# Row maxima split on GpSimd and stored by small DMAs; layer 0's attention output kept transposed

### What is the reference?

```python
# layer 0, attention: 16 heads of 16 columns, n = 4, s = 1024
q, k, v = ((x @ W).reshape(n, s, 16, 16) for W in (Wq, Wk, Wv))
attn = jnp.einsum('nqhd,nkhd->nqkh', q, k) * scale
attn = softmax(attn, axis=-2)                     # over k
z = jnp.einsum('nqkh,nkhd->nqhd', attn, v).reshape(n, s, 256)
out = x + jnp.einsum('nqd,de->nqe', z, Wout)
# layer 0, feed-forward: softmax gate over 10, top 2, 8 experts of 256 x 256
# layer 1, attention: 16 query heads share one key and one value head of 16 columns, no Wout
# layer 1, feed-forward: FFT along the columns, a frequency matrix, inverse FFT, bias
x = x + layernorm(part(layernorm(x)))             # for each of the four parts
```

### What does the change do?

The ring of both layers loses the item of maxima: GpSimd splits the columns of maxima, in two pairs of heads, and SyncE stores each piece from 128 partitions by 4 values into one row of `q_stack`; the queries of a score tile are therefore every fourth one. The columns of `v_group` that hold no V are all 1.0, so that the product gives the sums in 16 equal rows per head. Layer 1 keeps its output item. In layer 0 the ring loses it: SyncE packs the rows of z and the rows of sums with five DMAs per half into `z` and two weight buffers, VectorE inverts the sums (128 x 512, in the 16 halves in which a buffer is full), and GpSimd multiplies. In the mixture the transposes of z and ScalarE's copy go, and GpSimd copies the transposed z. Some periods of the SyncE and ScalarE loops of layer 0 are unrolled. `maxima_of_next(r)` is the number of ring items of the first four steps.

```diff
+def turned_z(m):
+    return m.z[:, :, :, :].rearrange("p g t n -> p (g t n)").rearrange("p (k t) -> p k t", t=S)
...
-            pool.memset(m.v_group[:, :, :, :, :], 0.0).then_inc(presets, 1)
-            pool.wait_ge(presets, 1)
-            pool.memset(m.v_group[:, :, :, :, DH:DH + 1], 1.0).then_inc(presets, 1)
+            pool.memset(m.v_group[:, :, :, :, :], 1.0).then_inc(presets, 1)
...
+        z_turned = turned_z(m)
+        sums = [w[:, :, :].rearrange("p c n -> p (c n)") for w in (m.wq0, m.wk0)]
+        Z_ROWS = ((0, 0, DH), (3 * DH, DH, 2 * DH), (7 * DH, 3 * DH, DH))
+        SUM_ROWS = ((DH, 0, 2 * DH), (5 * DH, 2 * DH, 2 * DH))
+        PACKS = 16 * (len(Z_ROWS) + len(SUM_ROWS))
...
-                if s == 2 and 0 <= n - 1 < HALVES:
+                if shared and s == 2 and 0 <= n - 1 < HALVES:
                     out.append((s, "out", None))
-                if s == 5 and 0 <= n + 1 < HALVES:
-                    out.append((s, "max", None))
...
-                if not static or 0 <= n + 1 < HALVES:
-                    nxt = (r + 1) % 2
-                    sp.wait_ge(item_done, start_of(J, r) + max_item(r) + 1)
-                    for side in range(2):
-                        for s in range(PARTS):
-                            row = side * ROW_TILE + ROWS + s
-                            dst = m.q_stack[row:row + 1, (r + 1) % 4, :, :].bitcast(F32)
-                            sp.dma_start(dst.rearrange("o h (t q) -> o (h t) q", q=P),
-                                         max_parts[side * SIDE:(side + 1) * SIDE, nxt, s, :].bitcast(F32)
-                                         ).then_inc(max_loaded[nxt], 16)
+                following = not static or 0 <= n + 1 < HALVES
+                if following:
+                    load_maxima(n, r, 0)
+                if not shared and (not static or 0 <= n - 1 < HALVES):
+                    pack_z(J, r)
+                if following:
+                    load_maxima(n, r, 1)
+            def load_maxima(n, r, pair):
+                nxt = (r + 1) % 2
+                sp.wait_ge(max_split, HPS * (n + 1) + pair + 1)
+                for side in range(2):
+                    for s in range(PARTS):
+                        row = side * ROW_TILE + ROWS + s
+                        dst = m.q_stack[row:row + 1, (r + 1) % 4, pair, :].bitcast(F32)
+                        first = side * SIDE + pair * QT
+                        sp.dma_start(dst.rearrange("o (q t) -> o q t", t=QT),
+                                     max_parts[:, nxt, s, first:first + QT].bitcast(F32)
+                                     ).then_inc(max_loaded[nxt], 16)
+            def pack_z(J, r):
+                old = r - 1
+                par, odd, k = old % 2, old // 2 % 2, J + old // 4
+                sp.wait_ge(zt_ready, PER * J + r)
+                if not odd and not (isinstance(J, int) and k < 1):
+                    sp.wait_ge(z_scaled, 2 * k + par - 1)
+                for at, to, rows in Z_ROWS:
+                    dst = z_turned[odd * GF + to:odd * GF + to + rows, bass.ds(k, 1), par * HQ:(par + 1) * HQ]
+                    sp.dma_start(dst.rearrange("p o q -> p (o q)"), zt[par][at:at + rows, :]).then_inc(z_packed[par], 16)
+                for at, to, rows in SUM_ROWS:
+                    sp.dma_start(sums[par][odd * GF + to:odd * GF + to + rows, :], zt[par][at:at + rows, :]
+                                 ).then_inc(z_packed[par], 16)
...
+            def v_copy(J, g):
+                columns = m.v_group[:, g % 2, :, :, :]
                 if shared:
-                    b = (2 * J + r) // (GROUPS // B)
+                    b = (2 * J + g) // (GROUPS // B)
                     src = m.v[:, bass.ds(b * (GROUPS // B), 1), :, 0:DH].rearrange("p o t (h d) -> p (o t) h d", h=1)
-                    src = src.to_broadcast([P, KT, HG, DH])
+                    src = src.to_broadcast([P, KT, HPS, DH])
+                    heads = columns.rearrange("p t (g j) (a d) -> p t g (j a) d", j=2, d=DH)
+                    for j in range(2):
+                        ins = pool.tensor_copy(heads[:, :, :, 3 * j, :], src)
                 else:
-                    src = m.v[:, bass.ds(2 * J + r, 1), :, :].rearrange("p o t (h d) -> p (o t) h d", h=HG)
-                pool.tensor_copy(m.v_group[:, r % 2, :, :, 0:DH], src).then_inc(v_ready, 1)
+                    src = m.v[:, bass.ds(2 * J + g, 1), :, :].rearrange("p o t (g j d) -> p (o t g) j d", j=2, d=DH)
+                    heads = columns.rearrange("p t (g j) (a d) -> p (t g) (j a) d", j=2, d=DH)
+                    ins = pool.tensor_copy(heads[:, :, 0::3, :], src)
+                ins.then_inc(v_ready, 1)
+            def period(J, r):
+                n = PER * J + r
+                static = isinstance(J, int)
+                following = not static or 0 <= n + 1 < HALVES
+                if following:
+                    split_maxima(J, r, 0)
+                if r % 2 == 0 and (not static or (n >= 2 and n // 2 + 1 < GROUPS)):
+                    pool.wait_ge(pv_done, n * KT)
+                    v_copy(J, r // 2 + 1)
+                if following:
+                    split_maxima(J, r, 1)
+                if not shared and (r - 1) // 2 % 2 == 1 and (not static or 0 <= n - 1 < HALVES):
+                    scale_z(J, r)
+                if not shared and r == HALVES - 2:
+                    pool.wait_ge(z_scaled, GROUPS // B)
+                    nxt["gpsimd"](pool, "early")
+            def split_maxima(J, r, pair):
+                n, par = PER * J + r, (r + 1) % 2
+                if pair == 0:
+                    ge(pool, max_loaded[par], MAX_LOADS * (2 * J + (r + 1) // 2))
+                def of_pair(ap):
+                    return ap.rearrange("p (i h t) -> p i h t", i=2, h=HPS)[:, :, pair, :]
+                high, low = (of_pair(max_parts[:, par, i, :]) for i in range(PARTS))
+                new = of_pair(minus_max[:, par, :])
+                zeros = m.zeros[:, 0:SIDE].rearrange("p (i t) -> p i t", i=2)
+                pool.wait_ge(item_done, start_of(J, r) + pair * maxima_of_next(r))
+                pool.tensor_tensor(high, new, zeros, ALU.add).then_inc(max_high, 1)
+                pool.wait_ge(max_high, HPS * (n + 1) + pair + 1)
+                pool.tensor_tensor(low, new, high.bitcast(F32), ALU.subtract).then_inc(max_split, 1)
+            def scale_z(J, r):
+                par, k = (r - 1) % 2, J + (r - 1) // 4
+                z = z_turned[:, bass.ds(k, 1), par * HQ:(par + 1) * HQ].rearrange("p o q -> p (o q)")
+                ge_bare(pool, sums_inverse, 2 * k + par + 1)
+                pool.tensor_tensor(z, z, sums[par], ALU.mult).then_inc(z_scaled, 1)
...
                 ins = pe.matmul(m.psum[:, S_BANK + 2 * slot + kh, :],
-                                m.q_stack[rows, half_r % 4, pair, t * P:(t + 1) * P],
+                                m.q_stack[rows, half_r % 4, pair, :].rearrange("r (q t) -> r q t", t=QT)[:, :, t],
                                 m.k_stack[rows, half_r // 2 % 2, pair, kh * 512:(kh + 1) * 512],
...
-                    if not shared and r == HALVES - 1 and s == 4:
-                        assert starts[r] % 2 == 0
-                        pe.wait_ge(item_done, starts[r] + 1)
-                        nxt["tensor"](pe, "turn")
+                            out_item(J, r, index, slot, r - 1)
                     if not shared and r == HALVES - 1 and s == 6:
+                        pe.wait_ge(item_done, starts[r])
                         nxt["tensor"](pe, "product")
...
+                if not shared:
+                    ge(act, z_packed[(r - 1) % 2], PACKS * (2 * J + (r - 1) // 2))
...
+                inverts = not shared and (r - 1) // 2 % 2 == 1 and (not isinstance(J, int) or 0 <= r - 1 < HALVES)
+                todo = ring(J, r)
+                for i, (s, kind, unit, index, slot) in enumerate(todo):
+                    if inverts and s == 6 and todo[i - 1][0] == 5:
+                        invert_sums(J, r)
                     banks = m.psum[:, S_BANK + 2 * slot:S_BANK + 2 * slot + 2, :]
                     dve.wait_ge(item_full, index + 1)
                     if kind == "unit":
                         par = (r + 1 if s < KT // 2 else r + 2) % 2
+                        n = PER * J + r
+                        if s == KT // 2 and unit < SIDE and not (isinstance(J, int) and n < 0):
+                            dve.wait_ge(max_split, HPS * (n + 1))
                         dve.tensor_reduce(minus_max[:, par, unit:unit + 1], banks, AX.XY, ALU.max,
                                           negate=True).then_inc(item_done, 1)
-                    elif kind == "max":
-                        par = (r + 1) % 2
-                        n = PER * J + r
-                        ge(dve, max_loaded[par], MAX_LOADS * (2 * J + (r + 1) // 2))
-                        row = banks[0:UNITS, 0, 0:P]
-                        chain.then(dve.tensor_copy(max_parts[:, par, 0, :], row))
```

(140 more changed lines are left out.)

4 lines of the change are left out of this document (removed).

### Where does the old version spend its time?

One profiled execution on the slowest core, in us unless ns is written; L12 is line 12 of the kernel. 1 busy time (PEld: TensorE's weight loads), 2 busy tenths in 40 slices (PEclk: granted clock), 3 DMA queues, 4 the chain that ended last, 5 costly groups with the idle time before them and its releaser, 6 DMA issues. The chain is left out here.

```text
span 2167.1 us, 37712 instructions
## 1 busy us (share of the span) xinstructions
PE 2055.4 (95%) x10928; PEld 964.6 (45%) x10928; DVE 1654.4 (76%) x2591; ACT 1305.3 (60%) x2516; POOL 195.6 (9%) x414
## 2 busy tenths in 40 slices
PE   7999999999999999899999889999999999999887
PEld 4543333333333333488888543333333333333244
DVE  5358888888888885287877558888888888888353
ACT  2307777777777777433332225767777777777564
POOL 2100000000000000122222200000000000000145
PEclk9959999999999999899999987999999999999677
DMA  8611111121111210000000160121111121111001
GB/s 283 222 31 30 32 37 30 31 50 30 37 30 37 44 30 2 1 1 0 0 0 1 62 154 16 38 43 32 31 38 30 31 52 31 38 30 23 1 18 60
DMA packets 59402, 91.32 MB, mean 42 GB/s; under 512 B 13353, under 2 KB 28338, under 8 KB 59314
## 3 DMA queue, kind: packets, MB, share of 16 engines
q1 hardware_dynamic: 58354, 89.50, 17.1%
q10 hardware_dynamic: 960, 0.85, 0.1%
HBM read 59.37 MB, written 29.88 MB: 41 GB/s over the span
## 5 line engine op out<-in xcount | busy, mean ns | idle before, releaser
L830 DVE TENSOR_REDUCE minus_max<-psum 128x1 f32<-128x1024 f32 x1024 | 1206.4, 1218 | 183.3 <-PE psum L691 183.1
L803 ACT ACTIVATE scratch<-psum 128x512 f32<-128x512 f32 x2048 | 1067.9, 604 | 422.8 <-PE psum L737 411.5
L737 PE MATMUL psum<-q_stack,k_stack 50*128 50x512 f32 x2048 | 810.0, 477 | 21.4 <-ACT scratch L803 20.9
L691 PE MATMUL psum<-k_stack,q_stack 48*128 48x512 f32 x2048 | 694.2, 451 | 40.3 <-DVE minus_max L830 22.6
L720 PE MATMUL psum<-scratch,v_group 128*32 128x512 f32 x4096 | 568.9, 628 | 3.8
L691 PEld LDWEIGHTS psum<-k_stack,q_stack 48*128 48x128 f32 x2048 | 323.8, 194 | 521.8 <-DVE minus_max L830 415.4
L737 PEld LDWEIGHTS psum<-q_stack,k_stack 50*128 50x128 f32 x2048 | 343.2, 190 | 220.9 <-ACT scratch L803 201.9
L992 PE MATMUL psum<-expert_w_sb,scratch 128*128 128x256 f32 x1024 | 236.2, 382 | 0.1
L992 PEld LDWEIGHTS psum<-expert_w_sb,scratch 128*128 128x128 f32 x1024 | 189.8, 190 | 29.1 <-DVE scratch L1223 3.3
L671 POOL COPY v_group<-v_res 128x512 f32 (+1 forms) x32 | 19.5, 614 | 1404.9 <-PE psum L720 1350.8
L720 PEld LDWEIGHTS psum<-scratch,v_group 128*32 128x32 f32 x4096 | 83.3, 109 | 140.4 <-ACT scratch L803 70.3
(11 more groups left out here) (119 smaller groups left out, 1214.1 us busy)
## 6 DMA issues: line engine op xcount, KB each, us to landing
q_stack<-q_parts SPq DMA_DIRECT2D x384, 64.0 KB, 2.2
k_stack<-k_parts SPq DMA_DIRECT2D x192, 128.0 KB, 4.4
q_parts<-scratch SPq DMA_DIRECT2D x16, 1024.0 KB, 4.2
k_parts<-scratch SPq DMA_DIRECT2D x8, 1024.0 KB, 4.4
x_res<-in_x SPq DMA_DIRECT2D x8, 512.0 KB, 6.5
q_stack<-max_parts SPq DMA_DIRECT2D x256, 4.0 KB
out<-x_res SPq DMA_DIRECT2D x8, 512.0 KB, 2.9
expert_w_sb<-in_expert_w SPq DMA_DIRECT2D x2, 1024.0 KB
```

What stands on the lines that cost most here:

```text
L691: ins = pe.matmul(m.psum[:, S_BANK + 2 * slot + kh, :], m.q_stack[rows, half_r % 4, pair, t * P:(t + 1) * P], m.k_stack[rows, half_r // 2 ...
L737: pe.matmul(m.psum[:, ST_BANK + i % ST_BANKS, :], m.k_stack[rows, r // 2 % 2, h // 2, s * P:(s + 1) * P], m.q_stack[rows, r % 4, h // 2, : ...
L803: act.activation(probs[s % P_SLOTS][:, h, :], m.psum[:, ST_BANK + i % ST_BANKS, :], ACT.Exp, scale=SCALE).then_inc(exp_done, 1)
L830: dve.tensor_reduce(minus_max[:, par, unit:unit + 1], banks, AX.XY, ALU.max, negate=True).then_inc(item_done, 1)
```

### How long did it take before?

| | before |
|---|---|
| median of 3 runs | 2167.23 us (2148.22 to 2173.89) |
| the profiled execution's own time | 2169.09 us |
| its span | 2167.1 us, 37712 instructions |
| TensorE matmul busy | 2055.4 us (95%) |
| VectorE busy | 1654.4 us (76%) |
| ScalarE busy | 1305.3 us (60%) |
| GpSimd busy | 195.6 us (9%) |
| VectorE maxima (L830) | 1024 x 1218 ns = 1206.4 us |
| ScalarE exponentials (L803) | 2048 x 604 ns = 1067.9 us |

### What was expected?

The prediction took the steps of layer 0's score ring, paced by VectorE's reductions of maxima, as the bound. From 2167 us it took 73 for ring and mixture, added 56 for inversions and 5 for the ends: 2155 us, range 2110 to 2200.

### Faster or slower?

The kernel now needs 3.3% more time.

| | before | after |
|---|---|---|
| median of 10 runs | 2171.84 us (2143.74 to 2188.04) | 2236.3 us (2220.08 to 2264.03) |
| ratio to before | | 1.0331, 95% interval 1.0276 to 1.0386 |
| VectorE busy | 1654.4 us | 1656.4 us |
| GpSimd busy | 195.6 us | 266.7 us |
| packets under 512 B | 13353 | 87593 |

The kernel is 3.3% slower, where 2155 us and no measurable change were forecast. The profiled execution of the changed kernel took 2258.91 us, longer than its median; a second profile of the same kernel, of an execution of 2224.12 us, is used beside it.

A forecast was written before the change was run, and what follows sets the result against it.

The forecast's parts named there:

- the plain step of 2.62 us: Layer 0's attention ring: VectorE reduces two maxima in 2.36 us, and the next pair starts 2.62 us after the last.
- the inversion was priced as a stall alone: Layer 0's ring: VectorE's reciprocal of 128x512 sums in 16 halves, nearly all showing, adds 16 x 3.5 = 56 us.
- The gain in the ring: Maxima leave the ring in both layers, 64 x 0.55 = 35 us; output leaves in layer 0, 32 x 0.65 = 21 us.
- The mixture: Mixture, TensorE busy without a gap: four of a pair's eight transposes go, saving 64 x 0.273 = 17 us.
- The ends of layer 0: A packing and a reciprocal now precede the mixture at layer 0's ends, which may cost 5 us more.
- The feared way to the other side: SyncE's loads and packings come late, scores wait 1.5 us per half: 96 us, near 2250; slower by over 2% given 0.17.

### Why was the prediction wrong?

The kernel was forecast at 2155 us (2110 to 2200), no measurable change, and measured 2236.3, a ratio of 1.0331.

**Main cause.** Two costs together outweigh what the change gives. The first is the load of every fourth query column into TensorE, 317 ns instead of 194, which lengthens the 512 steps of both layers by about 0.11 us each. The second is the 128x512 inversion in one piece, which holds the ring for 3.34 us; TensorE runs empty, and its clock falls to half for some of the next steps. With both undone the kernel took 0.983 of the time before; with only the inversion shortened 1.005; with only the loads put back as neighbours 1.019; with both costs 1.033 to 1.035. So the inversion is worth 0.029 to 0.035 (62 to 76 us), and the loads 0.015 to 0.021 (32 to 46 us) in the changed kernel. Put alone into the kernel before they cost 0.031 (68 us); by the steps of the traces, 0.055 us per maximum, it is 1024 x 0.055 = 56 us. By the traces of the changed kernel the loads are worth more: 28 halves differ by 30.2 us in layer 0 (627.4 against 597.2, the inversion short in both) and by 23.1 in layer 1 (643.4 against 620.3), which makes an estimate of 61 us for 64 halves. Each ratio is known to half a per cent to one and a half, so these runs do not fix the share of each more closely, and the shares need not add up exactly.

**The step that failed first: the sum had no term for the loads.** The forecast listed what leaves and what enters the ring, and took the plain step of 2.62 us as given. The diff changes an operand of an instruction that runs 2048 times: 128 neighbouring columns became every fourth one. In the kernel before with this single line changed, the step grew to 2.74 us and the ratio was 1.0314. VectorE, the pace of the ring, waits 0.39 us per step for the scores of TensorE instead of 0.26 to 0.30. A step has four such loads, 0.49 us longer together; 0.11 us of it shows. The Trainium skill has a rule that bears on this, in "Advanced Engine Details and Errata", section "SBUF Cachelines": it says that the lines are 16 bytes long and that full speed wants at least two hits in each. Every fourth fp32 value lies 16 bytes from the last, one hit to a line, and the trace agrees: 317 ns against 183 to 200 for the loads of neighbours. No run tries another stride, so that the lines are the reason is not shown.

**The step that failed second: the inversion was priced as a stall alone.** Its length was right: it was forecast at 3.4 to 4 us apiece from reciprocals of 2 and 16 columns, nearly all of it showing, 56 us in all. One takes 3.34 us. Of this the stall itself shows with about 2.5 us (two steps in 7.98 us, 740.07 to 748.05, where 5.5 was due). But a step or two later TensorE runs at 1.2 GHz for 7 to 17 us, with steps of 4.1 us, and an inversion costs 4.6 to 5.0 us in all, beside one of 16 columns. For this fall of the clock the sum had no term. That the long inversion with the gap that it leaves in TensorE is the cause, and not the transfers near it, is shown twice: with 16 columns inverted and all transfers kept, the granted clock over layer 0's ring is 0.99 instead of 0.89; with the same 512 columns inverted in eight pieces, more VectorE time than before, it stays up too (3.4 us of half clock, against 143 and 157), the inversion costs 1.0 us, and the kernel takes 1.010 of the time before. On the clock the Trainium skill, "TensorE: Matmul & The Clock Gate", section "HAM oscillation — how this bites in real kernels", tells of a loop whose waits bring the clock down in every turn. Here the wait is for VectorE, and the trace agrees that it recurs: 14 of 14 inversions in the ring, in both profiles of the changed kernel.

**The gain in the ring: right in sum, in part by luck.** Taking the maxima out of both layers and the output out of layer 0 was priced at 35 + 21 = 56 us, 1.2 us per half of layer 0 and 0.55 of layer 1. With both costs undone, 28 halves are 28.2 us shorter in layer 0 and 22.3 in layer 1: 1.0 and 0.8 us per half, 58 us for 64 halves. Layer 0 still pays for the short inversions, 14 of 0.24 us. Layer 1 had 20.5 us of half clock against 30.7 before, which by steps of 4.1 us instead of 2.62 is worth some 4 of its 22 us, an estimate. That the two layers' errors cancel to 2 us is chance.

**The mixture: too large.** Four transposes less per pair were priced at 17 us, 64 of 0.273 us, because TensorE was busy without a gap. But 273 ns is the mean duration of one, and these overlap: in the profile before, 92 of them are busy for 13.8 us together, 0.150 us each, and 64 of these are 9.6 us. A pair went from 18.78 to 18.35 us (11 pairs each, by VectorE's starts), 7 us for 16.

**The ends of layer 0: 5 us forecast, 9 measured.** From the last maximum to the first product with expert weights it took 53.9 us before and 62.8 us in both profiles of the changed kernel, 20.5 and 44.3 us of it at half clock. The packing need not be the cause: the kernel before with only the strided loads took 60.8 us here, 41.0 us of it at half clock. With the measured terms the forecast's sum becomes 2167 - 58 - 7 + (62 to 76) + (32 to 61) + 9, which is 2205 to 2248 us.

**The feared way to the other side did not come.** SyncE's scattered loads of maxima, had they arrived late, would have made the scores wait. With all 512 of them in place and the two costs undone the kernel is faster than before, with steps of 2.61 us.

### What carries over to other kernels?

Price the instructions that a diff rewrites as well as those that it adds or removes: an access pattern changed in an operand of a frequent instruction can cost as much as the change gains. One long instruction on the engine that sets the pace cost its own stall here and then what the starved engine's clock lost; cut into pieces that fit in the waits of the steps, the same work cost a fifth (1.0 against 4.6 to 5.0 us). Judge such pieces by the wait that they fill, not by the engine's busy time. Price overlapping instructions by the busy time of their group divided by their number, not by the mean duration of one.

### What did the runs show of the hardware that was not expected?

- A weight load of the scores (48 or 50 rows of 128 fp32 columns) took 183 to 200 ns from neighbours and 317 ns with a stride of 16 bytes. Of the 0.49 us that four of them add to a step, 0.11 us was not hidden behind the matmuls.
- Idle times of TensorE of 0.9 us in 3.3 and 1.2 us in the next 2.4, after a stretch without a gap, were followed by 1.2 GHz for 13.7 us, although TensorE was busy again throughout (4.00 us of 4.00); after the other long inversions it was 6.8 to 17.1 us.
- A reciprocal of 512 fp32 columns took 3.34 us, one of 64 columns 0.54; the first is close to what reciprocals of 2 and 16 columns (166 and 256 ns) had given.
